# Graph layers on one core: 128 of 1,024 attention-record gathers replaced by one-hot matrix products, with the softmax chunks done in pieces between them

### What is the reference?

```python
h = (x_flat @ W_gat).reshape(M, HEADS, NUM_EXPERTS)        # 4 x 4 values of a node
a_src = (h * att_src).sum(-1); a_dst = (h * att_dst).sum(-1)
e = leaky_relu(a_src[src] + a_dst[dst], 0.2)
e_max = segment_max(e, dst); ee = exp(e - e_max[dst])
alpha = ee / (segment_sum(ee, dst)[dst] + 1e-16)
agg = segment_sum(h[src] * alpha[:, :, None], dst)         # then layer norm, top 2 of 4 experts
for ei in range(NUM_EXPERTS):
    hh = gelu(x @ W1[ei] + b1[ei])
    out = out + g[..., None] * (hh @ W2[ei] + b2[ei])
```

### What does the change do?

For each of the chunks 8 to 15 the first 16 of 64 columns are no longer fetched: 128 columns of 1,024. They are looked up on chip, two columns at a time, at 65 points placed among the expert matmuls of couples 10 to 22. A source number is split in a node tile (0 to 48) and a lane (0 to 127). TensorE spreads a column's keys over the partitions (a matmul by a broadcast column of the identity); VectorE compares them with the lane numbers, which gives four one-hot matrices for each column (a fp32 128x1024 tile for two columns, in the space of `gat_lo` and `gat_hi`); TensorE multiplies these by `proj` (eight fp32 matmuls of up to 208 columns for two edge columns); VectorE masks out the one tile of 13 and sums over them into `rec`. The attention sums of these columns are worked out from the 16 values (`weigh_own`). `open_chunk` and `close_chunk` become generators whose pieces are spread over the points of a couple, and `AT` starts earlier and reaches 15 chunks instead of 10. The masks of the histogram move into a shared buffer `room`. Further waits on `arrived` count the fetched columns only.

```diff
--- before.py
+++ after.py
@@ -494,13 +494,14 @@
...
                 self.ps = sc.enter_context(nc.psum_tensor(f"{tag}_ps", [P, 512], F32))
-                self.eq_lo = [sb(f"{tag}_eq_lo{j}", [P, self.G, P], BF16, sc) for j in range(2)]
-                self.eq_hi = [sb(f"{tag}_eq_hi{j}", [P, self.G, KH], BF16, sc) for j in range(2)]
+                low, high = self.G * P // 2, self.G * KH // 2
+                self.eq_lo = [room[:, j * low:(j + 1) * low].bitcast(BF16).rearrange("p (g n) -> p g n", g=self.G) for j in range(2)]
+                self.eq_hi = [room[:, 2 * low + j * high:2 * low + (j + 1) * high].bitcast(BF16).rearrange("p (g n) -> p g n", g=self.G) for j in range(2)]
...
+                room = sb("s_room", [P, 768], F32, sc)
+                hist = Histogram("gat", sc, gat_lo, gat_hi, T, room)
...
-                AT = (14, 15, 15, 16, 16, 17, 18, 20, 22, 24)
+                AT = (12, 12, 13, 13, 14, 14, 15, 16, 17, 18, 20, 21, 22, 23, 24)
+                FIRST, OWN, MARKS, Q0, POINTS = 8, 16, 4, 10, 5
+                SPAN = -(-NT // MARKS)
+                TWOS = (GROUPS - FIRST) * OWN // 2
+                picked_cells = room[:, 0:2 * SPAN * C16]
+                rank_in, mask = room[:, 416:416 + P], room[:, 544:544 + 2 * SPAN].rearrange("p (n h) -> p n h", n=2)
+                lane4, key_rows = room[:, 570:570 + MARKS], carry[:, 0:P]
+                hot = [t[:, :].rearrange("p (n j e) -> p n j e", n=2, j=MARKS) for t in (gat_lo, gat_hi)]
+                att_s = sb("s_att", [P, C16], F32, sc)
+                psK, psP = hist.ps, sc.enter_context(nc.psum_tensor("s_psP", [P, 512], F32))
+                keys_turned, keyed, chosen, att_in = (sem(f"s_{n}") for n in ("keys_turned", "keyed", "chosen", "att_in"))
                 PLACED = 5 * GC
...
+
+                def fetched(c):
+
+                    return list(range(c * GC + (OWN if c >= FIRST else 0), (c + 1) * GC))
+
+                def column(i):
+
+                    return (FIRST + 2 * i // OWN) * GC + 2 * i % OWN
+
+                def point(q, k):
+
+                    i = (q - Q0) * POINTS + k
+                    return i if 0 <= i <= TWOS else None
...
@@ -1310,10 +1336,71 @@
                         positions.vector(e)
                         e.sem_inc(placed, 1)
 
+                        def prepare():
+                            ints, part = gat_lo[:, :].bitcast(I32), lambda t, k: t[:, k * P:(k + 1) * P]
+                            src = srt[:, FIRST * GC:T, 0].rearrange("p (c t) -> p c t", t=GC)[:, :, 0:OWN]
+                            cells = lambda ap: ap.rearrange("p (c t) -> p c t", t=OWN)
+                            st(v.tensor_single_scalar(cells(part(ints, 0)), src, 7, ALU.logical_shift_right))
+                            st(v.tensor_single_scalar(cells(part(ints, 1)), src, P - 1, ALU.bitwise_and))
+                            for j in range(MARKS):
+                                st(v.tensor_scalar(lane4[:, j:j + 1], split_gat[:, :], 1.0 / T, float(P * j - 1), ALU.mult, ALU.add))
+                            st.wait()
+                            high, low, mark_of, key = (part(gat_hi, k) for k in range(4))
+                            st(v.tensor_copy(high, part(ints, 0)))
+                            st(v.tensor_copy(low, part(ints, 1)))
+                            st.wait()
+                            st(v.tensor_scalar(mark_of, high, float(SPAN), None, ALU.is_ge))
+                            for j in range(2, MARKS):
+                                st.wait()
+                                st(v.scalar_tensor_tensor(out=mark_of, in0=high, scalar=float(SPAN * j), in1=mark_of, op0=ALU.is_ge, op1=ALU.add))
+                            st.wait()
+                            st(v.scalar_tensor_tensor(out=rank_in, in0=mark_of, scalar=-float(SPAN), in1=high, op0=ALU.mult, op1=ALU.add))
+                            st(v.scalar_tensor_tensor(out=key, in0=mark_of, scalar=float(P), in1=low, op0=ALU.mult, op1=ALU.add))
+                            mark["keys"] = st.k
+                            e.wait_ge(keys_turned, 1)
+                            st(v.tensor_copy(key_rows, psK[:, 0:P]))
+                            mark["hot", -1] = st.k
+
+                        def mark_sources(i):
+                            e.wait_ge(keyed, i + 1)
+                            if i >= 2:
+                                e.wait_ge(chosen, i - 1)
+                            shape = [P, 2, MARKS, P]
+                            st(v.tensor_tensor(hot[i % 2], psK[:, 0:2 * P].rearrange("p (n e) -> p n e", n=2).unsqueeze(2).to_broadcast(shape),
+                                               lane4.unsqueeze(1).unsqueeze(3).to_broadcast(shape), ALU.is_equal))
+                            mark["hot", i] = st.k
+
+                        def pick(i):
+                            n, shape = column(i), [P, 2, SPAN, C16]
+                            st(v.tensor_tensor(mask, rank_in[:, 2 * i:2 * i + 2].unsqueeze(2).to_broadcast([P, 2, SPAN]),
+                                               iota_row[:, 0:SPAN].unsqueeze(1).to_broadcast([P, 2, SPAN]), ALU.is_equal))
+                            e.wait_ge(chosen, i + 1)
+                            st.wait()
+                            cells = picked_cells.rearrange("p (n h x) -> p n h x", n=2, h=SPAN)
+                            st(v.tensor_tensor(cells, psP[:, 0:2 * SPAN * C16].rearrange("p (n h x) -> p n h x", n=2, h=SPAN),
+                                               mask.unsqueeze(3).to_broadcast(shape), ALU.mult))
+                            mark["read", i] = st.k
+                            st.wait()
+                            st(v.reduce_sum(rec[:, n:n + 2, HEADS:REC], picked_cells.rearrange("p (n h x) -> p n x h", n=2, h=SPAN), REDUCE_LAST))
+                            st.wait()
+
+                        def weigh_own(c):
+                            own, shape = slice(c * GC, c * GC + OWN), [P, OWN, C16]
+                            if c == FIRST:
+                                e.wait_ge(att_in, 16)
+                            prod = picked_cells[:, 0:OWN * C16].rearrange("p (t x) -> p t x", x=C16)
+                            st.wait()
+                            st(v.tensor_tensor(prod, rec[:, own, HEADS:REC], att_s[:, :].unsqueeze(1).to_broadcast(shape), ALU.mult))
+                            st.wait()
+                            st(v.reduce_sum(rec[:, own, 0:HEADS], prod.rearrange("p t (h x) -> p t h x", h=HEADS), REDUCE_LAST))
+                            st.wait()
+
                         def open_chunk(c):
 
                             t, F = span(c), fill[c % 2]
                             a_e, m_e = rec[:, t, 0:HEADS], rec[:, t, REC:RUN]
+                            if c >= FIRST:
+                                weigh_own(c)
                             e.wait_ge(fill_in[c % 2], 16 * (c // 2 + 1))
                             if c == 0:
                                 e.wait_ge(init_in, 16)
@@ -1323,7 +1410,8 @@
                                 st(v.tensor_tensor_scan(F[:, :, x], keep_t[:, t], F[:, :, x], init[:, x:x + 1], ALU.mult, ALU.add))
                             st.wait()
                             st(v.tensor_copy(init[:, :], F[:, GC - 1, :]))
-                            e.wait_ge(arrived[c], 16 * GC)
+                            yield
+                            e.wait_ge(arrived[c], 16 * len(fetched(c)))
                             st(v.tensor_tensor(peak[:, :, :], a_e, F[:, :, HEADS:2 * HEADS], ALU.max))
                             st(v.tensor_tensor(own_z[:, :, :], a_e, F[:, :, 0:HEADS], ALU.add))
                             st.wait()
@@ -1357,20 +1447,50 @@
                                 h = x if x < HEADS else (x - HEADS) // EXPERTS
                                 before = rec[:, t.start - 1, x:x + 1] if c else 0.0
                                 st(v.tensor_tensor_scan(rec[:, t, x], fade[c % 2][:, :, h], rec[:, t, x], before, ALU.mult, ALU.add))
+                                if x == REC // 2 - 1:
+                                    yield
                             st.wait()
                             mark["closed", c] = st.k
-                        for c in range(GROUPS + 1):
+                            yield
+
+                        def chunk_work(q):
+                            for c in chunks_after(q - 1):
+                                yield from close_chunk(c)
+                            for c in chunks_after(q):
+                                yield from open_chunk(c)
+
+                        prepare()
+                        for q in range(Q0, COUPLES):
+                            work = chunk_work(q)
+                            pieces = 2 * len(chunks_after(q - 1)) + 3 * len(chunks_after(q))
+                            per = -(-pieces // (POINTS - 1))
+                            for k in range(POINTS):
+                                i = point(q, k)
```

(66 more changed lines are left out.)

### What did one profiled run look like?

One profiled execution on the slowest core, in us unless ns is written; L12 is line 12 of the kernel. 1 busy time (PEld: TensorE's weight loads), 2 busy tenths in 40 slices (PEclk: granted clock), 3 DMA queues, 4 the chain that ended last, 5 costly groups with the idle time before them and its releaser, 6 DMA issues. The chain is left out here.

```text
span 4587.1 us, 62653 instructions
## 1 busy us (share of the span) xinstructions
PE 3692.8 (81%) x17474; PEld 3016.6 (66%) x17474; DVE 2244.2 (49%) x5524; ACT 764.3 (17%) x1361; POOL 3269.3 (71%) x3276
## 2 busy tenths in 40 slices
PE   3899999999999799999999999488899999700020
PEld 2678888888887688888888888366567667600010
DVE  6854555555554465665566656355520241311148
ACT  0122221211100122221111100022222333200000
POOL 2577777777776677777777777377777777777750
PEclk8899999999999899999999999699999999855555
DMA  6356665555554566656555554511212222211164
GB/s 208 113 197 220 203 199 200 192 185 184 173 163 140 168 211 216 209 196 196 190 193 185 171 169 151 120 31 31 43 29 50 63 68 49 79 17 26 15 229 184
DMA packets 286163, 650.01 MB, mean 142 GB/s; under 512 B 79411, under 2 KB 175444, under 8 KB 260605
## 3 DMA queue, kind: packets, MB, share of 16 engines
q0 software_dynamic: 131024, 271.43, 21.8%
q1 hardware_dynamic: 121617, 231.66, 15.1%
q10 hardware_dynamic: 33196, 142.92, 7.9%
HBM read 467.45 MB, written 186.31 MB: 143 GB/s over the span
## 5 line engine op out<-in xcount | busy, mean ns | idle before, releaser
L925 POOL DMA_INDIRECT e_got<-h_d,src_t x1960 | 1982.2, 1011 | 599.0 <-issue 431.4
L1016 PE MATMUL e_psA<-e_by_node,e_got 128*128 128x256 f32 x7840 | 1771.6, 382 | 60.0 <-SPq L1113 54.1
L1016 PEld LDWEIGHTS e_psA<-e_by_node,e_got 128*128 128x128 f32 x7840 | 1477.6, 191 | 268.0 <-issue 76.0
L1383 POOL DMA_INDIRECT rec<-gat_table,srt x1024 | 1052.5, 1028 | 344.7 <-issue 311.8
L875 DVE SCALAR_TENSOR_TENSOR e_by_node<-iota_row,rel_t,coef 128x256 f32<-128x256 f32 x1960 | 899.7, 482 | 344.5 <-PE e_psA L1016 331.3
L985 PE MATMUL e_psX<-basis,e_sums 128*128 128x256 f32 x3136 | 698.6, 381 | 16.3 <-DMA e_sums<-sums_d 16.3
L985 PEld LDWEIGHTS e_psX<-basis,e_sums 128*128 128x128 f32 x3136 | 599.7, 191 | 141.4 <-issue 45.9
L1052 ACT ACTIVATE e_stage<-e_psA 128x512 f32<-128x512 f32 x392 | 234.1, 597 | 2236.1 <-PE e_psA L1016 2236.1
L813 DVE TENSOR_TENSOR e_rooted_rows<-e_psX,e_bias 128x256 f32<-128x256 f32 x98 | 41.6, 425 | 796.5 <-PE e_psX L985 796.5
L1461 PE MATMUL f_psU<-f_xT,f_w 128*128 128x256 f32 (+1 forms) x1600 | 391.2, 391 | 47.4 <-ACT f_xT L1501 47.0
L1476 PE MATMUL f_psY<-f_w,f_hid 128*128 128x256 f32 x1568 | 390.8, 392 | 0.0
(11 more groups left out here) (354 smaller groups left out, 2279.5 us busy)
## 6 DMA issues: line engine op xcount, KB each, us to landing
sums_d<-e_stage ACTq DMA_DIRECT2D x98, 1024.0 KB, 4.7
e_sums<-sums_d SPq DMA_DIRECT2D x98, 1024.0 KB
e_got<-h_d,src_t POOLq DMA_INDIRECT x1960
y_d<-f_y ACTq DMA_DIRECT2D x24, 1024.0 KB
o_y<-y_d SPq DMA_DIRECT2D x45, 512.0 KB, 6.3
rec<-gat_table,srt POOLq DMA_INDIRECT x1024, 2.4
e_own<-h_d SPq DMA_DIRECT2D x98, 128.0 KB
run_d<-rec SPq DMA_DIRECT2D x16, 768.0 KB
```

The source lines that it names most:

```text
L925: e.indirect_dma_start(out=got[:, j, :], out_offset=None, in_=h_d[l][:, :], in_offset=bass.IndirectOffsetOnAxis(ap=src_t[:, s:s + 1], axis ...
L1016: m = nc.tensor.matmul(psA[:, bass.ds(places[s % 4] + c * (CELL // 2), CELL // 2)], got[:, j, c * P:(c + 1) * P], by_node[s % MADE][:, :, ...
L1383: e.indirect_dma_start(out=rec[:, n, 0:REC], out_offset=None, in_=gat_table[:, :], in_offset=bass.IndirectOffsetOnAxis(ap=srt[:, n, 0:1], ...
```

### How long did it take before?

| | |
|---|---|
| time, median of 3 runs | 4591.97 us |
| time of the profiled execution | 4588.78 us |
| its span in the profile | 4587.1 us |
| TensorE matmuls busy | 3692.8 us (81%) |
| GpSimd busy | 3269.3 us (71%) |
| VectorE busy | 2244.2 us (49%) |
| ScalarE busy | 764.3 us (17%) |
| record gathers (L1383) busy | 1052.5 us, 1,024 instructions |
| expert matmuls (L1461 and L1476) busy | 782.0 us |

### What was predicted before the run?

Gathers bound the stage; 170 us fewer gathers, less 10 to 20 us of stretching, meet TensorE's 205 us of added work near 4215 to 4225. Net gain about 150 us gives 4442 us, range 4418 to 4500.

### What happened to the run time?

Run time went down by 3.4%.

The changed kernel takes 4432.41 us, the median of 4 runs (4423.61 to 4435.3), against 4587.99 us before (4 runs: the three of above and one more). The ratio is 0.9656, with a 95% interval of 0.9635 to 0.9677: 3.4% faster. The profiled execution has a span of 4430.1 us, 157.0 us less than the 4587.1 us before.

What follows compares the result with a forecast made beforehand.

Steps and rivals of the forecast that it cites:

- The price of a gather: On GpSimd, 128 removed gathers at 1.33 us each, busy time plus issue, save 170 us; the last starts near 4200.
- TensorE's added work: Eight matmuls and two key spreads make 3.2 us a point, times 64 about 205 us; experts end near 4200.
- The waits on top: TensorE waits for VectorE, only in couples where two chunks are opened, 10 to 40 us; end at 4210 to 4240.
- VectorE's chain of a point: Three operations need 1.2 us, masking and sum about as much again: 2.7 us, between expert matmuls of 4 to 7 us.
- The gathers are stretched where VectorE is busy: 175 us of new VectorE work should slow the gathers by 10 to 20 us.
- Both paths then end the stage.: Gathers and TensorE's experts together end the stage about 20 us after 4215 to 4225, against 4391 before.
- The way to slower: Every point makes TensorE wait 3 us or more; experts end near 4400, time about 4620 us; chance of slower 0.04.

### Why was the prediction right?

It said 4442 us (4418 to 4500), 93% for faster; measured were 4432 us. The main cause is the one it named: indirect DMAs issued by GpSimd back to back are the path of this stage, so 128 fewer of them shorten it by nearly their full time. From the first to the last of them it was 162 us less, and nothing else in the span changed by more than about 4 us. Two runs show it from both sides. With the same 128 gathers left out and nothing in their place the ratio to the kernel before was 0.9666, against 0.9656 with the look-ups; with all 1,024 gathers back and the look-ups, the earlier `AT` and the softmax work in pieces kept it was 0.9999. What the look-ups cost on the path is less than these runs can tell from nothing.

Point by point:

- **The price of a gather.** The prediction took busy time plus issue of the mean gather, 1.33 us, and so 170 us. Measured were 162.1 us, 1.27 us each. This term was 8 us too large: the mean holds slow gathers that stayed. Above the median of 944 ns, 1,024 gathers were busy 86 us in all before (1052.5 - 1024 x 0.944), and 896 of them 81 us after (926.9 - 896 x 0.944). Of this, 28 us are in some 180 gathers beside VectorE's masks of the histogram, early in the stage, which the change doesn't touch (1.10 us each). The common gather costs 0.944 us and 0.305 us of issue, 1.25 us in all, 160 us for 128.
- **TensorE's added work.** Predicted 205 us. Measured from 3450 us to the end of the experts: 710.65 us busy instead of 509.79, 201 us more. This term was sized right. The waits on top were not: 10 to 40 us were expected for VectorE, 0.4 us came, and TensorE's waits for ScalarE at the starts of the couples shrank from 33.2 to 13.5 us. The experts ended at 4177 us and not at 4210 to 4240.
- **VectorE's chain of a point** (comparison, product, sum, and a small mask that the prediction left out). Predicted 2.7 us; 1.22 + 0.59 + 0.86 + 0.19 = 2.9 us.
- **"The gathers are stretched where VectorE is busy", 10 to 20 us.** This step failed. It was read from two windows of the trace before, with 81 gathers in 100 us where VectorE is idle and 69 where it is 48% busy. In the second window four gathers take 4.3 us each instead of 0.94, 13 of the 15 us that the 12 missing gathers stand for, and all four lie beside one operation, the scans that close a chunk (next section). The look-ups add none of it: with VectorE's busy time up by 181 us and all gathers kept, they took 1431.8 us against 1431.3.
- **"Both paths then end the stage."** They did not. The last gather started at 4212 us, where it was expected (4210 to 4220), but the experts ended 33 to 63 us earlier than expected, for want of the waits: VectorE waited 39.5 us for the last gathers with everything else done. With 64 more gathers left out (ratio 0.9554) these became 81.3 us shorter, but the stage only 41.5 us, and then the experts' end was the limit. The balance was near, but the changed kernel lies on the gathers' side of it.
- **The way to slower**, in which every point makes TensorE wait 3 us for VectorE, did not come: VectorE waited 302.8 us for TensorE. Even with each couple's softmax work done whole after its first point, TensorE waited 30.3 us only.

Two errors had opposite signs: the gathers' price was taken 8 us too high, and a stretching of 10 to 20 us was added where none came. That they nearly cancel is luck: the forecast gain was 150 us and the measured one 156. The other 4 us between 4442 and 4432 are in the median of the kernel before, 4592 us with three runs and 4588 with four.

### What does stretch a gather

The long gathers are not spread evenly. Here is one, in the changed kernel, from the timeline of GpSimd and VectorE:

```profile
3872.43 1.15 POOL L1503 DMA_INDIRECT rec<-gat_table,srt  x1 [0.30 <-issue]
...
3872.79 5.83 DVE L1449 TENSOR_TENSOR_SCAN rec<-s_fade,rec 128x64 f32<-128x64 f32 x20
3873.88 0.97 POOL L1503 DMA_INDIRECT rec<-gat_table,srt  x1 [0.30 <-issue]
3875.15 4.29 POOL L1503 DMA_INDIRECT rec<-gat_table,srt  x1 [0.30 <-issue]
...
3879.74 0.94 POOL L1503 DMA_INDIRECT rec<-gat_table,srt  x1 [0.30 <-issue]
```

Closing a chunk means 20 scans of 0.29 us, back to back. The gather that starts 2.4 us into them takes 4.29 us instead of 0.94 and ends 0.8 us after the last scan. It is not held for being beside a scan: the one ahead of it lies wholly within the scans and takes 0.97 us. Each of the 14 chunks that the kernel before closed while it gathered has one such gather, of 4.0 to 4.4 us; the last four start at 4046, 4129, 4213 and 4297 us.

How long it is held goes with the length of the scans. `close_chunk` can now be left after ten scans, and at three of 14 chunks look-up work comes between the halves. One half, in the changed kernel, with the gather that starts 2.4 us into it:

```profile
3924.32 2.96 DVE L1449 TENSOR_TENSOR_SCAN rec<-s_fade,rec 128x64 f32<-128x64 f32 x10
...
3926.68 1.42 POOL L1503 DMA_INDIRECT rec<-gat_table,srt  x1 [0.31 <-issue]
```

It takes 1.42 us, and it, too, ends 0.8 us after the last scan. Beside these six halves no gather took over 1.71 us. So, counting gathers of over 2 us, there were 15 before and 12 after (one of each is the first gather of all, which has no scan beside it). There were 15 again in the two runs in which nothing parts the halves: without look-ups, and with each couple's softmax work done whole. There the gathers took 1276.4 and 1274.7 us against 1269.2, 7.2 and 5.5 us longer. The large operations of the look-up (comparison, product with the mask, sum) left the gathers alone.

That the unbroken scans hold the gather is read from where it lies and from the halves; no run here took the scans away or changed them alone, and why one gather passes and the next doesn't stays open. The Trainium skill, page "SBUF — State Buffer", section "SBUF: two separate sides", says that VectorE and GpSimd share a pair of ports as an exclusive lock, held for a whole instruction, and that a VectorE operation with two inputs in SBUF takes it against a GpSimd instruction that reads SBUF. The trace agrees in part. A gather takes its offsets from a tile in SBUF (`srt`), the scans have two inputs there, the one-hot comparison and the product with the mask have one of theirs in PSUM, and the sum has only one input. But a lock for one instruction of 0.29 us doesn't by itself explain a gather held through the last twelve scans, nor the one of 0.97 us ahead of it among them.

### What carries over to other kernels?

When one engine's queue of small DMAs is the path, work moved off it is worth its full price until the next engine's end is reached. Here 128 gathers gave 162 us, and of the next 64 only 41.5 of 81 us were to be had. Read both ends in the stage (377 us apart before, 35 us after), and size the move by the gap. Price the removed instruction by its median and issue time, and leave the long ones out unless they belong to the instructions that go. An idle engine's time is free only as long as the waits between engines stay one-sided: here VectorE waited for TensorE (302.8 us) and TensorE next to never for VectorE (0.4 us), so 201 us of matmuls and 181 us of masks cost nothing.

### What did the hardware show that was not expected?

With more matmuls in the stage the granted clock rose: in the window from 3650 to 3750 us, where TensorE was busy 98.27 us instead of 89.08, it went from 0.97 to 1.00 of the 2.4 GHz level. And TensorE finished later without the look-ups than in the kernel before, at 4124 us instead of 3993 with the same expert matmuls: ScalarE's exponentials of a chunk stand between two couples, earlier in the order than their records arrive, and TensorE waited 142.9 us behind them. The look-ups that came with that order filled these waits, so that the experts ended only some 50 us later with them (4177 us) although they are 201 us of matmuls.

The long gathers, set out above, were the other thing: 4.29 us against 0.94, once for a chunk closed in one piece, and 1.1 to 1.7 us beside each half where the scans were parted.
